# Waiting instructions dropped or moved in a graph network kernel, and its segment maxima cut into five pieces

## The edit

Waits that another wait already implies are left out on all engines. Others move behind a register load or to the operation that first needs them. In layer 2 ScalarE squares the relative rows in place instead of into the buffer FAR. In layer 0 the maxima of a part are no longer computed at the hook: five steps ahead of it start the pieces, of which VectorE does 0, 2 and 4 (scans; ends and carries; final scans) and TensorE 1 and 3 (its two hops), each at the end or the start of a step. ScalarE's exponential stays at the hook. TensorE now waits for the gathered rows ahead of its second product (it did not before), and VectorE waits for the loaded messages ahead of the one-hot. The order of VectorE's message product and score reduction is exchanged.

```diff
@@ -239,6 +239,14 @@
         LAG = sz.part_iters + 1
         hooks = [m * sz.part_iters + LAG for m in range(PARTS)]
+
+        PART_STEPS = sz.part_iters * UNROLL
+        PIECES_FROM = LAG * UNROLL - 5
+
+        def piece(i, u):
+
+            m, k = divmod(i * UNROLL + u - PIECES_FROM, PART_STEPS)
+            return (m, k) if 0 <= m < PARTS and k < 5 else (None, None)
         def layer0_steps(eng, fn, hook=None):
...
@@ -899,8 +907,7 @@
             def step(i, u):
                 q, slot, turn, v = at(i, u, 0)
                 if live(q):
-                    wait(sp, gated["pre_done"], q - RING + 1)
-                    wait(sp, gated["far_known"], q - 1)
+                    wait(sp, gated["st_made"], q - 1)
                     sp.dma_start(RELROW[:, v % 2, :], reld.rearrange("(q r) e -> q (r e)", r=QUAD)[bass.ds(q, 1), :]
                                  .to_broadcast([P, QUAD * P])).then_inc(rel_loaded[v % 2], 16)
                     for j, first in enumerate(registers(sp, SROW, q, sz.edge_end)):
@@ -941,7 +948,8 @@
                     row(q, slot)
                 q, slot, turn, _ = at(i - LAG, u, 0)
                 if messages and valid(q):
-                    sp.wait_ge(mv_stored[slot], (turn + 1) * 16)
+                    if q >= NQ - 2 * RING:
+                        sp.wait_ge(mv_stored[slot], (turn + 1) * 16)
                     wait(sp, weighted["weighted"], q - RING + 1)
                     sp.dma_start(MV[:, slot, :, :].rearrange("p j d -> p (j d)"),
                                  mvd[bass.ds(q, 1), :, :].rearrange("o p f -> (o p) f")).then_inc(mv_loaded[slot], 16)
@@ -1033,11 +1041,9 @@
             sp.wait_ge(out_stored, 16 * (WTURNS_ALL + 1))
-        def pe_agg(pe, n, q, slot, par, rhs, width, banks=None, depth=2):
+        def pe_agg(pe, n, q, slot, par, rhs, width, banks=None):
             s = ps[n]
-            pe.wait_ge(s["onehot_ready"], q + 1)
-            wait(pe, s["rows_added"], (q + 1 - depth) * QUAD)
             for j in range(QUAD):
                 last = nc.tensor.matmul((PSA if banks is None else banks)[:, par, j, 0:width], S[:, slot, j, :], rhs(j), start=True, stop=True)
             last.then_inc(s["agg_done"], 1)
...
@@ -1166,20 +1175,29 @@
                     last = nc.tensor.matmul(dst, lhs, rhs, start=True, stop=True)
                 last.then_inc(hop_out, 1)
+            def ends(m):
+                pe.wait_ge(s["grp_copied"], (m + 1) * sz.chunk)
+                wait(pe, w["grp_copied"], m * sz.chunk - 1)
+                hop((FMAX[:, sz.span - 1:sz.span], ident[:, :], ENDS[:, 0:P]), (FMAX2[:, 0:1], ident[:, :], ENDS[:, P:2 * P]))
+
             def carries(m):
-                pe.wait_ge(s["grp_copied"], min((m + 1) * sz.chunk + 1, sz.groups))
                 wait(pe, w["grp_copied"], m * sz.chunk)
-                hop((FMAX[:, sz.span - 1:sz.span], ident[:, :], ENDS[:, 0:P]), (FMAX2[:, 0:1], ident[:, :], ENDS[:, P:2 * P]))
                 hop((CLINE(2), small[0:1, 3:4], CARRIES[:, 0:1]), (CLINE(3), small[0:1, 3:4], CARRIES[:, 1:2]))
-                pe.wait_ge(exp_in, m + 1)
             def step(i, u, scores, messages):
+                m, k = piece(i, u)
+                if k == 1:
+                    ends(m)
+                if k == 3:
+                    carries(m)
                 q, slot, turn, v = at(i, u, -1)
                 if scores and valid(q):
-                    pe.wait_ge(s["st_made"], q + 1)
                     wait(pe, s["multiplied"], q - 1)
                     blocks = registers(pe, BROW, q, NB)
+                    pe.wait_ge(s["st_made"], q + 1)
                     for j in range(QUAD):
+                        if j == 1:
+                            pe.wait_ge(ps[0]["gathered"][slot], gathered_by(q, slot, turn))
                         last = nc.tensor.matmul(QD[v % 2][:, j, :], ST[:, v % 2, j, :],
                                                 QT[:, bass.ds(blocks[j], 1), :].rearrange("p o d -> p (o d)"), start=True, stop=True)
                     last.then_inc(s["q_spread"], 1)
@@ -1203,6 +1221,8 @@
                         wait(pe, s["grp_copied"], i * 2 - 1 + (u > 0))
                     else:
                         wait(pe, s["grp_copied"], sz.groups)
+                    if i in hooks and u == 0:
+                        pe.wait_ge(carries_read, hooks.index(i) + 1)
                     nc.tensor.transpose(AEP, ATS[:, (v // 4) % 2, :], ident[:, :]).then_inc(w["grp_turned"], 1)
                 q, slot, turn, v = at(i - LAG, u, -3)
                 if messages and valid(q):
@@ -1213,10 +1233,10 @@
                     pe.wait_ge(w["grp_copied"], hooks.index(i) * sz.chunk + 1)
                     pe.wait_ge(s["grp_copied"], min(i * 2, sz.groups))
                     hop((CLINE(5), CLINE(4)[:, 24:24 + HEADS], HOP[:, 0:HEADS]))
-                if isinstance(i, int) and i == LAG - 1 and u == UNROLL - 1:
+                if isinstance(i, int) and i == LAG - 2 and u == UNROLL - 1:
                     for n in range(2):
                         hop(*((BRKC[:, n * PARTS + k:n * PARTS + k + 1], ident[:, :], BREAKS[:, k * P:(k + 1) * P]) for k in range(PARTS)))
-            layer0_steps(pe, step, carries)
+            layer0_steps(pe, step)
             pe_proj(pe, 1)
             pe_degree(pe)
             pe.wait_ge(mixed["settled"], TURNS_ALL)
@@ -1232,7 +1252,6 @@
                     blocks = registers(pe, BROW, q, NB)
                     pe.wait_ge(ea_loaded[slot], (turn + 1) * 64)
-                    wait(pe, s["gate_done"], 2 * (q - 1))
                     for j in range(QUAD):
                         nc.tensor.matmul(QD[v % 2][:, j, :], EA[:, slot, j, :], W[:, 4 * D:5 * D], start=j == 0, stop=False,
                                          skip_group_check=True)
@@ -1356,8 +1375,9 @@
                     nc.scalar.copy(AE[:, (v // 4) % 2, :], AEP).then_inc(w["grp_copied"], 1)
                 q, slot, turn, v = at(i - LAG, u, -2)
                 if messages and valid(q):
+                    if v % 4 == 0:
+                        act.wait_ge(w["grp_copied"], group_of(i - LAG, u, -2) + 1)
                     wait(act, ps[1]["agg_done"], q - 1)
-                    wait(act, w["grp_copied"], group_of(i - LAG, u, -2) + 1)
                     nc.scalar.copy(WM[:, v % 2, :, D:D + HEADS],
                                    AE[:, (v // 4) % 2, (v % 4) * 32:(v % 4) * 32 + 32].rearrange("p (j h) -> p j h", j=QUAD)
                                    ).then_inc(w["prob_put"], 1)
@@ -1366,7 +1386,9 @@
                     act.wait_ge(row_loaded[slot], (turn + 1) * 16)
                     far = RELROW0[:, slot, :]
                     nc.scalar.activation(far, far, ACT.Square, bias=minus_p).then_inc(s["far_known"], 1)
-                    wait(act, s["q_spread"], q - 1)
+                    qm = (i - LAG) * UNROLL + u - 2
+                    if not (messages and 2 <= qm < NQ):
+                        wait(act, s["q_spread"], q - 1)
                     act.wait_ge(s["far_known"], q + 1)
                     nc.scalar.activation(ST[:, v % 2, :, :].rearrange("p j e -> p (j e)"), far, ACT.Relu, bias=1.0, scale=-1.0
                                          ).then_inc(s["st_made"], 1)
@@ -1392,23 +1414,21 @@
             def spread_rows(q, turn, v):
                 act.wait_ge(rel_loaded[v % 2], (turn + 1) * 16)
-                nc.scalar.activation(FAR, RELROW[:, v % 2, :], ACT.Square, bias=minus_p).then_inc(s["far_known"], 1)
-                wait(act, s["pre_done"], q - 1)
+                far = RELROW[:, v % 2, :]
+                nc.scalar.activation(far, far, ACT.Square, bias=minus_p).then_inc(s["far_known"], 1)
                 act.wait_ge(s["far_known"], q + 1)
-                nc.scalar.activation(ST[:, v % 2, :, :].rearrange("p j e -> p (j e)"), FAR, ACT.Relu, bias=1.0, scale=-1.0
+                nc.scalar.activation(ST[:, v % 2, :, :].rearrange("p j e -> p (j e)"), far, ACT.Relu, bias=1.0, scale=-1.0
                                      ).then_inc(s["st_made"], 1)
             def step(i, u):
                 q, slot, turn, v = at(i, u, -1)
                 if live(q):
                     act.wait_ge(s["pre_done"], q + 1)
-                    wait(act, ps[3]["agg_done"], q - 1)
                     nc.scalar.activation(RHS[:, v % 2, :, D:2 * D], QD[v % 2], ACT.Sigmoid).then_inc(s["gate_done"], 1)
                     wait(act, s["multiplied"], q)
                     nc.scalar.activation(GATEP, QD[v % 2], ACT.Sigmoid).then_inc(s["gate_done"], 1)
                 q, slot, turn, v = at(i, u, 1)
                 if live(q):
-                    wait(act, s["st_made"], q)
                     spread_rows(q, at(i, u, 1, 2)[2], v)
                 turn_root(settled, i, u, 3, GATE_STEPS, GATE_SPREAD)
                 now = turn_at(i, u, 4)
@@ -1458,14 +1478,14 @@
                 q, slot, turn, v = at(i, u, 0)
                 n = shared_at(q, SHARED_ADD)
                 if n is not None:
```

(122 more changed lines are left out.)

## The computation

```python
edge_index = jnp.stack([src, dst])
h = jnp.maximum(_layernorm(x, axis=-1), 0.0)
x = x + _L0_gnn_ref(h, ...)      # attention
h = jnp.maximum(_layernorm(x, axis=-1), 0.0)
x = x + _L1_gnn_ref(h, src, dst)  # degrees
h = jnp.maximum(_layernorm(x, axis=-1), 0.0)
x = x + _L2_gnn_ref(h, edge_index, edge_attr_128, ...)  # gates
h = jnp.maximum(_layernorm(x, axis=-1), 0.0)
x = x + _L3_gnn_ref(h, edge_index, ...)  # means

# layer 0, over edges:
a = jnp.einsum('eho,eho->eh', kw, q[dst]) * rel_pri * inv_sqrt_d
m = jnp.einsum('ehd,hdo->eho', v[src], rel_msg)
amax = jax.ops.segment_max(a, dst, num_segments=N)
ae = jnp.exp(a - amax[dst])
asum = jax.ops.segment_sum(ae, dst, num_segments=N)
attn = ae / asum[dst]
h_agg = jax.ops.segment_sum(m * attn[..., None], dst, num_segments=N)

# layer 2, over edges:
gates = jax.nn.sigmoid(x_row @ W_src + x_col @ W_dst + edge_attr @ W_edge)
messages = x_row @ W_msg * gates
out = jax.ops.segment_sum(messages, col, num_segments=n)
normalizer = jax.ops.segment_sum(gates, col, num_segments=n)
```

## Baseline

| what | value |
|---|---|
| time, median of 3 runs | 6022.19 us (6019.68 to 6031.85) |
| profiled execution, its own time | 5978.27 us |
| span of the profiled execution | 5976.5 us |
| instructions | 65859 |
| GpSimd busy | 3389.3 us (57%) |
| TensorE matmuls busy | 3147.5 us (53%) |
| VectorE busy | 3115.5 us (52%) |
| ScalarE busy | 1482.0 us (25%) |
| mean DMA rate | 103 GB/s |

### Its profile

How to read it: one execution, slowest core, us unless ns; L and a number is a source line. 1 busy time by engine, 2 the same in 40 slices (tenths; PEclk the granted TensorE clock), 3 DMA queues, 4 the chain that set the end, 5 groups by cost and what they waited for, 6 DMA issues and landing times. The chain is left out here.

```text
span 5976.5 us, 65859 instructions
## 1 busy us (share of the span) xinstructions
PE 3147.5 (53%) x15785; PEld 2580.1 (43%) x15785; DVE 3115.5 (52%) x8346; ACT 1482.0 (25%) x2846; POOL 3389.3 (57%) x3531
## 2 busy tenths in 40 slices
PE   6434444434454444444445777777778535443433
PEld 4333434334344333333333666666666434433332
DVE  6556655555587555544444555555555435433334
ACT  2222222222212000001112444444444311111112
POOL 2555655656521666666663555555555466666664
PEclk8666766667766555556667888889888755555556
DMA  3555665666641111112224555555555411111111
GB/s 88 143 159 162 171 177 164 173 170 171 176 114 39 45 46 47 46 51 57 58 57 81 139 140 139 139 141 142 140 138 144 83 48 49 50 50 49 50 49 39
DMA packets 533638, 615.94 MB, mean 103 GB/s; under 512 B 95885, under 2 KB 418126, under 8 KB 533264
## 3 DMA queue, kind: packets, MB, share of 16 engines
q0 software_dynamic: 141168, 347.22, 22.1%
q1 hardware_dynamic: 392096, 264.52, 16.8%
HBM read 527.32 MB, written 84.05 MB: 102 GB/s over the span
## 5 line engine op out<-in xcount | busy, mean ns | idle before, releaser
L813 POOL DMA_INDIRECT G<-tab,SRC x2640 | 2550.6, 966 | 1896.9 <-issue 756.6
L1583 DVE TENSOR_TENSOR ACCR<-ACCR,PSA 128x128 f32 (+2 forms) x3488 | 1112.8, 319 | 1333.0 <-remote 843.7
L1042 PE MATMUL PSA<-G,S 128*128 128x128 f32 x3326 | 762.1, 394 | 598.1 <-issue 394.8
L877 POOL DMA_INDIRECT G<-tab,MV x783 | 739.9, 945 | 379.2 <-issue 224.0
L1042 PEld LDWEIGHTS PSA<-G,S 128*128 128x128 f32 x3326 | 660.7, 291 | 670.0 <-issue 656.0
L1042 PE MATMUL PSA<-FLG,S 128*128 128x256 f32 x1760 | 527.0, 452 | 271.8 <-DVE FLG L2172 263.8
L1042 PEld LDWEIGHTS PSA<-FLG,S 128*128 128x128 f32 x1760 | 383.1, 224 | 482.1 <-DVE FLG L2172 362.4
L1183 PE MATMUL PB<-QTR,ST 128*128 x1792 | 341.8, 351 | 353.3 <-issue 148.4
L1183 PEld LDWEIGHTS PB<-QTR,ST 128*128 128x128 f32 x1792 | 301.1, 254 | 387.9 <-issue 386.7
L1566 DVE TENSOR_TENSOR S<-PB,REL 128x512 f32<-128x512 f32 x664 | 454.8, 685 | 5.8
L2172 DVE TENSOR_TENSOR FLG<-G,PB 128x512 f32<-128x512 f32 x220 | 150.3, 683 | 466.0 <-ACT PB L1408 416.3
(11 more groups left out here) (416 smaller groups left out, 4346.0 us busy)
## 6 DMA issues: line engine op xcount, KB each, us to landing
mvd<-G SPq DMA_DIRECT2D x224, 256.0 KB
MV<-mvd SPq DMA_DIRECT2D x224, 256.0 KB
SCR<-in_ea_t SPq DMA_DIRECT2D x880, 64.0 KB
G<-tab,SRC POOLq DMA_INDIRECT x2640
S<-relt SPq DMA_DIRECT2D x224, 128.0 KB
SCR<-reld SPq DMA_DIRECT2D x220, 128.0 KB
G<-tab,MV POOLq DMA_INDIRECT x783
tab<-SCR SPq DMA_DIRECT2D x57, 128.0 KB
```

The costliest lines, as they stand in the source:

```text
L813: nc.gpsimd.indirect_dma_start(out=rows[:, slot, j, :], out_offset=None, in_=table, in_offset=bass.IndirectOffsetOnAxis(ap=SRC[:, k:k + 1] ...
L877: nc.gpsimd.indirect_dma_start(out=whole_rows(q, j), out_offset=None, in_=tab1, in_offset=bass.IndirectOffsetOnAxis(ap=SRCALL[:, k:k + 1], ...
L1042: last = nc.tensor.matmul((PSA if banks is None else banks)[:, par, j, 0:width], S[:, slot, j, :], rhs(j), start=True, stop=True)
L1583: v_.tensor_tensor(rows, rows, banks[:, par, j, 0:width], ALU.add).then_inc(s["rows_added"], 1)
```

## Timing with the edit

Change in run time: -1.7%.

The kernel after the change takes 5921.42 us, the median of four runs (5913.51 to 5923.03), against 6020.93 us of the kernel before (6018.37 to 6031.85): 99.5 us less, a ratio of 0.9829 with a 95% interval of 0.9812 to 0.9846.

A forecast was written before the change was run, and what follows sets the result against it. The prediction took layer 0 to be bound by GpSimd's gathers, which stop when their ring is full and wait for VectorE's product. 6022 - 75 (split) - 11 (dropped waits) = 5936 us, range 5840 to 6015 us.

The forecast's parts named there:

- The hook costs gather time: Layer 0, 14 parts: each hook costs about 7.5 us of gather time beyond the usual stop, at most 105 us.
- The discount: Layer 0: 75 us taken of at most 105 us, since the untouched usual stops may take some back.
- the dropped waits: Gated stage, 220 steps: fewer waits on TensorE and ScalarE give, by a guess, 0.05 us a step, 11 us.
- The wait for the hop: Layer 0, at the hook: VectorE's maxima take 16.5 us, with 7.03 us of waiting for TensorE's hop.
- The scans stay but cost nothing: Layer 0: four scans and the subtraction, some 5.6 us, stay, but five steps of VectorE's slack take them.
- The way to the slower side: Layer 0: earlier waits on VectorE and TensorE lengthen 56 rounds by 2 us, losing 112 us: 6048 us; slower 0.09.

## Afterwards

### Why the prediction was right

**The cause.** The change gains about 100 us (6020.9 to 5921.4 us), and the cause is the split of the segment maxima of layer 0. With the split alone, and every wait of the kernel before, the kernel took 5945.1 us against 6041.7 us on the same chip, 96.6 us less, the ratio of the whole change (0.983). Everything else alone, some 3700 waiting instructions less and VectorE's operations in their new order, took 6017.0 us there, 24.8 us less. Before, the maxima of each of 14 parts of layer 0 were computed at a hook, in one piece and with two round trips to TensorE, and at the repeated hooks the gathers stood still for 11.1 us on average; a part of 16 quads went from 110.5 to 103.7 us.

**The forecast as a whole.** It was 5936 us with a range of 5840 to 6015 us, 86 us below the 6022.2 us then known; the measured time is 15 us below it.

**The hook costs gather time: right in its sum.** The prediction compared two stops of GpSimd, 12.16 us at a hook and 4.67 us at a usual place, and took the difference of 7.5 us for each of 14 hooks, 105 us at most. A part of 16 quads became 6.8 us shorter, or 95 us for 14. Over eleven parts of the kernel before, the stops at the hooks were 11.1 us on average and the others 4.3 us, again 6.8 us apart. So the comparison of stops on the engine that issues the gathers was a good measure, with each of the two stops a little above its average.

**The discount was wrong.** The prediction took 75 us of these 105 us, since other stops might take some of it back. Little was taken back: 96.6 us came with the split alone. This term was 22 us too small. The term for the dropped waits, 11 us, went the other way, as nothing of it could be measured on top of the split. The sum came within 15 us in part because the two errors have opposite signs, which was luck.

**The wait for the hop was read from an untypical hook.** The prediction put 7.03 us of waiting for TensorE's answer (a hop) at the centre of the hook. Over all 14 hooks VectorE stood 47.0 us ahead of the copy of the hop's answer, 3.4 us each, in seven of them behind a remote wait of 5.5 us each. With the two hops left out, and all else at the hook, the kernel took 5990.8 us, 50.9 us less. So about half of the gain goes with the two round trips. The other half, 45.7 us, is the difference of the two runs; it is put down to the remaining work, 9.6 us of scans, copies and subtraction in one piece, which no longer holds up products and additions, but no run shows that by itself, nor how much of it comes from TensorE no longer waiting at the hook for VectorE's last scans. The rows agree with it: at eleven of the 14 hooks the next gather began 9.6 to 9.8 us after the copy, whether VectorE had waited 1.25 or 7.03 us, against 1.97 us after VectorE went on at the usual stop; and most of the 7.03 us passed while GpSimd was still gathering. The forecast's mechanism had both halves, but no price for either.

**The scans stay but cost nothing: right.** With the scans and the subtraction cut to a quarter of their columns, the kernel after the change took 5941.4 us against 5929.2 us, so their time was not to be gained. VectorE, 48.4 us less busy, stood 57.0 us more at another round trip to TensorE that the change leaves as it was.

**The dropped waits: small, as forecast, and lost beside the split.** The prediction gave them 11 us in the gated layer, from one wait less on TensorE and three on ScalarE in each step; the traces have two less on TensorE, about two on VectorE, three on ScalarE and one on SyncE. Alone they gave 24.8 us, and on top of the split nothing that could be measured: 0.9833 with the split alone, 0.9829 and 0.9837 in two measurements of the whole change, where gains that add up would have given 0.979. The split alone and the whole change were timed on different chips, each against the kernel before, so a small gain may hide in that comparison. On one chip the gated layer took 1507.7 and 1511.7 us in the traces of two kernels with these waits (the split alone, and the hook without its hops) and 1493.1 us without them; four more traces without them, three of these on another chip, have 1489.1 to 1496.0 us. That speaks for a gain of some 15 us in that layer. Against it stands the trace of the kernel before, with 1484.9 us, of an execution that was 43 us shorter than the median. Where the rest of the 24.8 us comes from, and where the gain goes with the split, stays open. In layer 0 the moved waits gained nothing: beside the kernel with the waits of layer 0 put back, GpSimd was busy 3364.8 us instead of 3405.5 us over the whole kernel, but stood 312.5 us instead of 260.2 us for VectorE's product, and the time changed by 0.4 us.

**The way to the slower side did not occur.** It was feared that VectorE's earlier wait for the message load and TensorE's wait for the gather would lengthen each round of the ring by 2 us, 112 us in all. With both put back where they were, and the other waits of layer 0 too, the kernel took 5928.8 us against 5929.2 us.

### What to carry to other kernels

Where an engine that feeds a loop also has to make a round trip through another engine (scan, hop, scan), cut the round trip into pieces and put a step or two of the loop's own work between question and answer; here that gained 6.8 us at each of 14 places, and leaving out the round trips alone gained about half as much. Price such a place by the stops of the engine that feeds the loop, here GpSimd's, on average over several places, and not by the wait inside one instance, which went from about 1 us to 7 us in one trace. Look for round trips that stay, too: a saving of work elsewhere can turn up as waiting there, as it did when the scans were cut to a quarter of their columns. Waiting instructions that another wait implies were worth little here: some 3700 fewer gave 0.5% alone and nothing measurable beside the larger change.

### What was unexpected

TensorE's answer to VectorE came at very different times after the same matmuls. In the kernel before, TensorE's record of one hop

```profile
1218.05 1.01 PE L1166 MATMUL PB<-ident,ACCR 128*1 128x128 f32 x4 [6.52 <-issue]
```

ends at 1219.06, and VectorE's copy starts at

```profile
1224.87 0.41 DVE L1942 COPY ACCR<-PB 1x256 f32<-1x256 f32 x1 [7.03 <-remote]
```

while at the hook ahead of it the same copy waited 1.25 us:

```profile
1114.95 0.41 DVE L1942 COPY ACCR<-PB 1x256 f32<-1x256 f32 x1 [1.25 <-PE PB L1166]
```

GpSimd's last gather ahead of the long one began at

```profile
1221.41 0.95 POOL L813 DMA_INDIRECT G<-tab,SRC  x1 [0.30 <-issue]
```

so the answer came 2.5 us after GpSimd stopped. The Trainium skill, "Perfetto Trace Analysis", section "Tensor Engine Instruction (MATMUL, LD_WEIGHTS)", says that the end which the profiler gives for a TensorE instruction is estimated from its size and an SBUF delay, and not observed. The 5.8 us between the recorded end and the copy agree with a record that does not show when the result was announced. The other answers fall into the same two kinds. In the eight traces, the copy of the first hop and the rescaling operation waited over 3 us in 47 cases. In 45 of them VectorE went on 1.0 to 3.2 us after the end of GpSimd's last gather before a stop, and only in two while gathers were being issued. At seven of the 14 hooks before, the wait was 1.25 us or less, and VectorE went on 0.04 us after TensorE's recorded end, at four of them in the middle of a gather. So an answer is late only at times, and a late one mostly comes when the gathers stop. Whether the gathers held it back wasn't tried. The wait of VectorE's additions that the profile calls remote, 843.7 us before and 753.8 and 813.5 us in two traces after, may be of this kind in part; that was not tried either.

The second surprise is that less work on VectorE made the kernel slower: with the scans cut to a quarter of their columns 5941.4 us against 5929.2 us. The traces show the place, the round trip for the rescaling, where VectorE's wait was 80.2 us instead of 23.2 us and ten of 13 answers were late instead of two. What made them late stays open.
